# Layer 0 attention: exponentials kept in PSUM in three score buffers, and their two fp16 parts transposed by DMA instead of by TensorE

## The edit

For each tile the exponentials are now written back over the scores in PSUM. ScalarE writes their high fp16 part into SBUF in one instruction of 1024 columns, VectorE the low part in one more, and SyncE issues two DMA transposes for the tile, of 128 x 1024 fp16 each, into a ring of four buffers; TensorE no longer transposes them. A score buffer is free when the low part has been written, and there are three of them; the product with V comes two tiles later than before (LAG), into two tiles side by side, and VectorE sums them in pairs. One of the four filter products of a head on GpSimd is made by ScalarE (`middle_tap`). The zero rows are written in pieces of 128 rows, one behind the transposes of each tile. The first projections of the next batch are issued ahead of the last two products with V, and the loads for the second stage go from the second batch to the end of the attention. In the first layer norm a square root on ScalarE is replaced by logarithm and exponential as elsewhere, with one more step on VectorE. Heads 0, 1 and the last two are outside the loops, and the loops hold six heads.

```diff
+    RINGP = 4
+    LEAD, LAG = 2, 2
+    SPAN = 6
...
-        SC = [at(16 + 4 * i, S) for i in range(2)]
-        PT_hi = at(24, 2 * KB).bitcast(F16).rearrange("p (t q) -> p t q", q=P)
-        PT_lo = at(26, 2 * KB).bitcast(F16).rearrange("p (t q) -> p t q", q=P)
+        P_buf = [at(k, S) for k in (0, 4, 16, 20)]
+        P_hi = [p[:, 0:2 * KB].bitcast(F16) for p in P_buf]
+        P_lo = [p[:, 2 * KB:4 * KB].bitcast(F16) for p in P_buf]
+        PT_buf = [at(48 + 4 * i, S, space=arena) for i in range(RINGP)]
+        PT_hi = [p[:, 0:2 * KB].bitcast(F16).rearrange("p (t q) -> p t q", q=P) for p in PT_buf]
+        PT_lo = [p[:, 2 * KB:4 * KB].bitcast(F16).rearrange("p (t q) -> p t q", q=P) for p in PT_buf]
+        tap_mid = at(24, S)
         tap = at(28, S)
...
-        bank = [ctx.enter_context(nc.psum_tensor(f"bank{i}", [P, 512], F32)) for i in range(4)]
+        score_c = ctx.enter_context(nc.psum_tensor("score_c", [P, 1024], F32))
+        pv_banks = [ctx.enter_context(nc.psum_tensor(f"pv_bank{i}", [P, 512], F32)) for i in range(2)]
+        bank = [score_c[:, 0:512], score_c[:, 512:1024], pv_banks[0][:, :], pv_banks[1][:, :]]
         score_a = ctx.enter_context(nc.psum_tensor("score_a", [P, 1024], F32))
         score_b = ctx.enter_context(nc.psum_tensor("score_b", [P, 1024], F32))
-        scores = [score_a, score_b]
+        scores = [score_a, score_b, score_c]
 
         wide = [score_a[:, 0:512], score_a[:, 512:1024], score_b[:, 0:512], score_b[:, 512:1024]]
+        first_ps = [bank[0], bank[1], wide[0], wide[1]]
+        qkv_ps = [bank[0], bank[1]] + wide
+        pv_tiles = [b.rearrange("p (k n) -> p k n", n=64)[:, 0:2, 0:VW] for b in bank[2:4]]
 
...
 
+            def transpose_probs(t):
+
+                r = t % RINGP
+                sp.wait_ge(s_p_hi, t + 1)
+                if t >= RINGP:
+                    sp.wait_ge(s_pv, t - RINGP + 1)
+                sp.dma_start_transpose(PT_hi[r], P_hi[r]).then_inc(s_pt[r], 16)
+                sp.wait_ge(s_p_lo, t + 1)
+                sp.dma_start_transpose(PT_lo[r], P_lo[r]).then_inc(s_pt[r], 16)
+                if t < BLANKS:
+                    sp.dma_start(routed_dram[t * P:(t + 1) * P, :], blank).then_inc(s_blank, 16)
+
             def attention_batch(b):
 
                 sp.wait_ge(s_h0, 2 * (b + 1))
                 for g in range(G):
                     load_batch((b + 1) % B, g)
+                for t in range(b * TILES, (b + 1) * TILES):
+                    transpose_probs(t)
                 sp.wait_ge(s_att, (b + 1) * T)
                 sp.dma_start(a_dram[b], A[:, :, :]).then_inc(s_afree, 16)
...
             sp.wait_ge(s_ident, 1)
-            for x in range(NX + 1):
-                first, rows = x * REGION, REGION if x < NX else ROWS - TRASH
-                sp.dma_start(routed_dram[first:first + rows, :].rearrange("(p k) e -> p k e", p=P),
-                             blank.unsqueeze(1).to_broadcast([P, rows // P, E])).then_inc(s_blank, 16)
             for b in range(B):
                 attention_batch(b)
-                if b == 1:
-                    for n in range(2):
-                        sp.wait_ge(s_afree, 48)
-                        load_heads(n)
-                        load_rows(n)
             sp.wait_ge(s_h0, 2 * (B + 1))
             load_mod(0)
             sp.wait_ge(s_att, B * T)
+            for n in range(2):
+                load_heads(n)
+                load_rows(n)
             load_rows(2)
             load_rows(3)
             load_mod(1)
...
-                    for t in (1, 2):
-                        nc.gpsimd.tensor_scalar(tap, K_raw[:, c, t:t + S], filt_h[i][:, c, t:t + 1], None, ALU.mult)
-                        nc.gpsimd.drain()
-                        last = nc.gpsimd.tensor_tensor(Kt[i][:, c, :], Kt[i][:, c, :], tap, ALU.add)
-                        if t == 2:
+                    for t in (2, 1):
+                        if t == 1 and c == 0:
+                            pool.wait_ge(s_mid, b * NK + h)
+                            tick(0)
+                        else:
+                            nc.gpsimd.tensor_scalar(tap, K_raw[:, c, t:t + S], filt_h[i][:, c, t:t + 1], None, ALU.mult)
+                            nc.gpsimd.drain()
+                        last = nc.gpsimd.tensor_tensor(Kt[i][:, c, :], Kt[i][:, c, :],
+                                                       tap_mid if t == 1 and c == 0 else tap, ALU.add)
+                        if t == 1:
                             last.then_inc(s_kt, 1)
                         nc.gpsimd.drain()
 
...
-            def score_tile(b, h, i, qt):
-
+            def score_tile(b, h, hs, qt):
+
+                i, lt = hs % 2, hs * T + qt
                 if qt == 0:
                     pe.wait_ge(s_kt_lo, b * (H0 * C) + h * C + C)
+                if lt >= 3:
+                    pe.wait_ge(s_p_lo, b * TILES + h * T + qt - 2)
                 q = slice(qt * P, (qt + 1) * P)
                 for half in range(2):
                     ks = slice(half * N, (half + 1) * N)
                     for c in range(C):
                         for w, k in ((Q_hi, Kt_hi), (Q_hi, Kt_lo), (Q_lo, Kt_hi)):
-                            last = mm(scores[qt % 2][:, ks], w[:, c, q], k[i][:, c, ks],
+                            last = mm(scores[lt % 3][:, ks], w[:, c, q], k[i][:, c, ks],
                                       start=(c == 0 and w is Q_hi and k is Kt_hi), stop=(c == C - 1 and w is Q_lo))
                 last.then_inc(s_score, 1)
 
-            def transpose_probs(b, h, qt):
-                pe.wait_ge(s_exp, b * TILES + h * T + qt + 1)
-                for half in range(2):
-                    for k in range(4):
-                        kt = half * 4 + k
-                        last = nc.tensor.transpose(bank[half][:, k * P:(k + 1) * P],
-                                                   SC[qt % 2][:, kt * P:(kt + 1) * P], ident[:, :])
-                    last.then_inc(s_tr, 1)
-
-            def times_v(b, h, i, qt):
-
+            def times_v(b, h, hs, qt):
+
+                i, lt, r = hs % 2, hs * T + qt, qt % RINGP
+                t = b * TILES + h * T + qt
                 if qt == 0:
                     pe.wait_ge(s_vhead, b * H0 + h + 1)
-                pe.wait_ge(s_pt_lo, b * TILES + h * T + qt + 1)
+                if lt >= 4 and qt % 2 == 0:
+                    pe.wait_ge(s_sums, b * (TILES // 2) + h * (T // 2) + qt // 2 - 1)
+                pe.wait_ge(s_pt[r], 32 * (b * (TILES // RINGP) + h * (T // RINGP) + qt // RINGP + 1))
+                pv = pv_tiles[qt // 2 % 2][:, qt % 2, :]
                 for kt in range(T):
-                    mm(bank[2 + qt % 2][:, 0:VW], PT_hi[:, kt, :], V_head[i][:, kt, :],
-                       start=(kt == 0), stop=False)
-                    last = mm(bank[2 + qt % 2][:, 0:VW - D0], PT_lo[:, kt, :], V_head[i][:, kt, 0:VW - D0],
+                    mm(pv, PT_hi[r][:, kt, :], V_head[i][:, kt, :], start=(kt == 0), stop=False)
+                    last = mm(pv[:, 0:VW - D0], PT_lo[r][:, kt, :], V_head[i][:, kt, 0:VW - D0],
                               start=False, stop=(kt == T - 1))
                 last.then_inc(s_pv, 1)
 
-            def attention_head(b, h, i, last_head):
+            def attention_head(b, h, hs):
 
                 for qt in range(T):
-                    transpose_probs(b, h, qt)
-                    if qt + 2 < T:
-                        score_tile(b, h, i, qt + 2)
-                    elif not last_head:
-                        score_tile(b, h + 1, 1 - i, qt + 2 - T)
+                    if qt + LEAD < T:
+                        score_tile(b, h, hs, qt + LEAD)
+                    elif hs < H0 - 1:
+                        score_tile(b, h + 1, hs + 1, qt + LEAD - T)
                     else:
-                        transpose_first(b * G + G, qt + 2 - T)
-                    times_v(b, h, i, qt)
+                        pe.wait_ge(s_p_lo, b * TILES + (TILES - T + qt))
+                        transpose_first(b * G + G, qt + LEAD - T)
+                    if qt >= LAG:
+                        times_v(b, h, hs, qt - LAG)
+                    elif hs > 0:
+                        times_v(b, h - 1, hs - 1, T - LAG + qt)
...
                 transpose_first(0, g)
+            project_qkv(0, range(4))
             with pe.Fori(0, B) as b:
-                project_qkv(b)
+                project_qkv(b, range(4, 12))
                 pe.wait_ge(s_q_lo, (b + 1) * C)
                 pe.wait_ge(s_v, b * 4 + 4)
-                score_tile(b, 0, 0, 0)
-                score_tile(b, 0, 0, 1)
-                with pe.Fori(0, H0 // 2 - 1) as pair:
-                    for i in range(2):
-                        attention_head(b, pair * 2 + i, i, False)
-                attention_head(b, H0 - 2, 0, False)
-                attention_head(b, H0 - 1, 1, True)
-            pe.wait_ge(s_pt_lo, B * TILES)
-            pe.wait_ge(s_hT0, 4 * (B + 1))
```

(254 more changed lines are left out.)

2 lines of the change are left out of this document (1 added, 1 removed).

## What the kernel has to compute

```python
scores = jnp.einsum('bhqd,bhkd->bhqk', Q, K) / np.sqrt(dh).astype(np.float32)
x = scores.transpose(0, 2, 1, 3).reshape(b * s, h, s)
x = lax.conv_general_dilated(x, conv_w, window_strides=(1,), padding=[(KS // 2, KS // 2)], dimension_numbers=('NCW', 'OIW', 'NCW'))
x = x + conv_b[None, :, None]
scores = x.reshape(b, s, h, s).transpose(0, 2, 1, 3)
weights = jax.nn.softmax(scores, axis=-1)
out = jnp.einsum('bhqk,bhkd->bqhd', weights, V).reshape(b, s, e)
return out @ Wo.T + bo
```

## Baseline

| | |
|---|---|
| time, median of 3 runs | 3585.58 us (3584.57 to 3586.13) |
| the profiled execution's own time | 3586.34 us, span 3584.2 us |
| TensorE matmuls (PE) busy | 3230.7 us, 90% of the span |
| VectorE (DVE) busy | 2348.9 us, 66% |
| ScalarE (ACT) busy | 1944.1 us, 54% |
| GpSimd (POOL) busy | 2144.6 us, 60% |
| chain of work that ended last | PE 81%, DVE 6%, ACT 3%, issue 3%, POOL 2%, DMA 1% |
| of that chain, by line | scores L775 39%, transposes of the exponentials L784 13%, products with V L794 and L796 6% |

### Its profile

One profiled execution on the slowest core, in us unless ns is written; L12 is line 12 of the kernel. 1 busy time (PEld: TensorE's weight loads), 2 busy tenths in 40 slices (PEclk: granted clock), 3 DMA queues, 4 the chain that ended last, 5 costly groups with the idle time before them and its releaser, 6 DMA issues.

```text
span 3584.2 us, 69524 instructions
## 1 busy us (share of the span) xinstructions
PE 3230.7 (90%) x24612; PEld 2610.2 (73%) x24612; DVE 2348.9 (66%) x5100; ACT 1944.1 (54%) x3102; POOL 2144.6 (60%) x1340
## 2 busy tenths in 40 slices
PE   3999999999999899999899999878888887499990
PEld 1788888688888688888688888645555555399990
DVE  2677777677777677777677777747676766345544
ACT  2666665566666566666566666534334333266661
POOL 0788884588887388888188888311112121377766
PEclk8999999999999999999999999989999998699995
DMA  6900000000000100000000000100101000377754
GB/s 220 339 0 0 0 0 1 25 0 0 0 0 1 48 1 0 0 0 0 25 1 0 0 0 0 51 21 18 36 18 60 7 30 15 112 255 234 231 179 141
DMA packets 150089, 185.22 MB, mean 52 GB/s; under 512 B 12096, under 2 KB 123464, under 8 KB 149968
## 3 DMA queue, kind: packets, MB, share of 16 engines
q1 hardware_dynamic: 137024, 162.60, 13.9%
q0 software_dynamic: 6752, 19.94, 1.7%
q10 hardware_dynamic: 6192, 1.11, 0.2%
HBM read 114.63 MB, written 68.99 MB: 51 GB/s over the span
## 4 chain that ended last, share of the span: by engine, by line
PE 81%; DVE 6%; ACT 3%; issue 3%; POOL 2%; DMA 1%; DVEq 1%; ACTq 1%; SPq 1%; POOLq 0%
PE score_a L775 20%; PE score_b L775 19%; PE bank L784 13%; PE bank L794 4%; PE bank L873 3%; PE bank L885 2%; PE bank L796 2%; PE bank L930 2%; PE bank L947 2%; POOL work L696 1%; PE bank L1026 1%; PE bank L1028 1%; PE score_b L1028 1%; PE score_b L1026 1%; PE score_b L1027 1%
## 5 line engine op out<-in xcount | busy, mean ns | idle before, releaser
L1196 ACT ACTIVATE work<-bank 128x512 f16<-128x512 f32 x1024 | 555.6, 594 | 771.5 <-PE bank L784 771.5
L775 PE MATMUL score_a<-split 128*128 128x512 f32 x3072 | 771.8, 400 | 9.0 <-DVE work L1960 9.0
L775 PE MATMUL score_b<-split 128*128 128x512 f32 x3072 | 765.0, 398 | 0.0
L592 POOL TENSOR_SCALAR work<-work,filt_h 128x1024 f32<-128x1024 f32 x240 | 683.5, 2848 | 20.4 <-issue 20.4
L1584 DVE SCALAR_TENSOR_TENSOR work<-bank,work 128x512 f16<-128x512 f32 x1024 | 659.0, 685 | 24.3 <-ACT work L1196 24.0
L775 PEld LDWEIGHTS score_a<-split 128*128 128x128 f32 x3072 | 562.5, 190 | 118.1 <-issue 10.6
L775 PEld LDWEIGHTS score_b<-split 128*128 128x128 f32 x3072 | 558.2, 188 | 106.2
L784 PE MATMUL bank<-ident,work 128*128 128x128 f32 x4096 | 548.6, 277 | 0.1
L1566 DVE TENSOR_REDUCE bank<-score_b 128x1 f32<-128x1024 f32 x256 | 315.4, 1232 | 244.9 <-PE score_b L775 244.9
L1566 DVE TENSOR_REDUCE bank<-score_a 128x1 f32<-128x1024 f32 x256 | 315.5, 1233 | 241.6 <-PE score_a L775 241.6
L784 PEld LDWEIGHTS bank<-ident,work 128*128 128x128 f32 x4096 | 438.9, 141 | 1.8 <-ACT work L1185 1.8
(11 more groups left out here) (286 smaller groups left out, 5514.4 us busy)
## 6 DMA issues: line engine op xcount, KB each, us to landing
work<-in_L_ffn_W_dram SPq DMA_DIRECT2D x117, 512.0 KB, 4.8
routed_rows_scratch<-KV SPq DMA_DIRECT2D x8, 4352.0 KB, 30.5
work<-routed_rows_scratch SPq DMA_DIRECT2D x39, 256.0 KB, 4.4
expert_rows_scratch<-work SPq DMA_DIRECT2D x39, 256.0 KB, 4.3
X<-in_L_attn_query_dram SPq DMA_DIRECT2D x10, 512.0 KB, 8.3
heads_scratch<-work SPq DMA_DIRECT2D x4, 1024.0 KB, 5.3
arena<-heads_scratch SPq DMA_DIRECT2D x8, 512.0 KB, 4.0
arena<-in_L_attn_query_dram SPq DMA_DIRECT2D x8, 512.0 KB, 6.2
```

Source lines behind the costliest of these rows:

```text
L592: nc.gpsimd.tensor_scalar(tap, K_raw[:, c, t:t + S], filt_h[i][:, c, t:t + 1], None, ALU.mult)
L775: last = mm(scores[qt % 2][:, ks], w[:, c, q], k[i][:, c, ks], start=(c == 0 and w is Q_hi and k is Kt_hi), stop=(c == C - 1 and w is Q_lo))
L1196: nc.scalar.activation(PT_hi[:, 4 * half:4 * half + 4, :].rearrange("p a b -> p (a b)"), bank[half][:, :], ACT.Copy, scale=PSCALE).then_in ...
```

## On the chip

The edit saved 6.9% of the run time.

The kernel with the change takes 3337.86 us (median; 3334.71 to 3341.94), against 3585.07 us for the kernel before: a ratio of 0.9313, 95% interval 0.9297 to 0.9329, or 247 us less.

A forecast was written before the change was run, and what follows sets the result against it. TensorE was taken to pace the attention, its 25.4 us per head plus 2 us of stalls giving 27.5 instead of 32.7: 333 us over 64 heads, and perhaps 30 us from start and transitions, so 3225 us, range 3120 to 3470.

The forecast's parts named there:

- About 2.6 us for both: DMA queue: a tile's two 256 KB transposes take about 2.6 us at a plain store's rate, under the pace.
- the slow case that had been feared: DMA transposes: 2.3 us each, one after the other, 4.6 us per tile, kernel about 3850 us; chance of slower 0.18.
- the 5.3 us that a store four times as large took: DMA: a plain store of 1024 KB landed in 5.3 us, the rate used for the transposes.
- The floor of 3.17 us per tile: Attention, TensorE: its own work per tile without transposes, about 3.17 us; at most 471 us saved over 512 tiles.
- The stalls of 2 us per head: Attention: 2 us per head expected on TensorE's 25.4, as three engines come close to the same pace.
- the 27.5 forecast: Attention: us per head of 8 tiles after the change, instead of 32.7; 5.2 us by 64 heads, 333 us.
- GpSimd's work of about 25 us per head: GpSimd per head: products, sums and splits 22.8 us, plus some 2 us of small work.
- the queue's sum: DMA queue per tile: only the two transposes counted, about 2.6 us.
- The 30 us forecast for a shorter start and shorter transitions between batches: Outside the steady heads: transitions between batches and the shorter start give back perhaps 30 us more.

## Looking back

### Why the prediction was right, and where its sum was short

The main cause of the 247 us is the one forecast: TensorE set the pace of the attention, and the change took eight transposes per tile off it. In the chain of the kernel before they took 0.92 us of the 4.09 us from one tile's scores to the next. With eight transposes of no use put back on TensorE, and all else left as changed, the kernel took 3619.0 us against 3337.9: 281 us, more than the whole gain.

The two fp16 parts can go by DMA because their transposes just keep up: 1.24 and 1.33 us of the queue for each tile. About 2.6 us for both had been forecast, and the slow case that had been feared, 2.3 us for each, didn't come. That the size came out so well is partly luck. It was scaled from the 5.3 us that a store four times as large took from issue to landing, and by that measure a transpose takes 3.2 us and not 1.3; what agrees is the time in the queue. Nor was there much room: between 1620 and 2040 us, with the transposes almost alone on them, the 16 DMA engines were busy for 88% of the time, and between 650 and 1070 us, with zero rows, all of it.

The time forecast, 3225 us, was 113 us too low; the gain was 247 us instead of 360. The steps, one by one:

- The floor of 3.17 us per tile, TensorE's own work without the transposes, was too low. Undisturbed, it goes from tile to tile in 3.23 to 3.28 us after the change. The term that was mis-sized is the transposes. The 0.92 us of the chain reckons to the end of the last transpose; from the start of the first to the start of the next scores it was 0.83 us, and that is what went. Scores and products with V need what they needed, 3.24 to 3.26 us before. Over 512 tiles 0.83 us is 425 us at most, and not 471.
- The stalls of 2 us per head, allowed for three engines at nearly the same pace, were too few. The mean head took 28.6 us against the 27.5 forecast; over 64 heads that is about 70 us, of which the floor has a part. The kernel before, too, took a little less than the 32.7 us per head that were reckoned from its step per tile: 32.4 on average, which is some 17 us less to gain. The largest single cause shown is one that the prediction did not have at all. The maximum of a row moved from PSUM to SBUF, so the small instruction that makes the exponential's bias had two tensor inputs in SBUF and waited for GpSimd's sums of two SBUF tensors to end: 526 ns on average and up to 2461, where the kernel before took 219 every time. Rewritten with one tensor input, with the same arithmetic, it took 273 ns every time, and the kernel 3291.2 us, 46.6 us less. Of the 113 us that is about two fifths.
- This agrees with the Trainium skill, page "SBUF — State Buffer", section "Who interferes with whom": a VectorE instruction with two SBUF inputs contends with a GpSimd instruction that reads SBUF, and one with at most one SBUF input outside the two-port modes does not. The trace is narrower on one point: GpSimd's sums held the bias to their end (72 of 73), but its product with one tensor input (2.85 us) only up to 1.12 us after the product began, so that 115 of the 158 biases that began during it did not wait.
- That GpSimd's work of about 25 us per head fits was right: 24.9 us measured. With one of its products left out, 2.85 us less per head, the kernel took 3335.9 us, no change; left out beside the rewritten bias, it took 3292.2 us, again no change. GpSimd's 48% of the chain of waits was therefore not work that set the pace.
- The zero rows for the routing, of which a piece now goes through the same DMA queue behind the transposes of each of the first 288 tiles, were left out of the queue's sum. With them, a tile takes 3.34 us of the queue, above TensorE's step. In the changed kernel this does not show: heads with and without zero rows take 28.3 and 28.5 us (the first head of a batch and the one at the loop's step back left out). With the bias freed it shows, as 27.7 us against 26.8. By that, an estimate from one trace: 0.9 us by 36 heads, about 32 us of the 66 us still missing there. That the zero rows are the cause is argued; no run left them out.
- One head per batch, near the point where the loop over six heads steps back, takes 31 to 33 us after the change; no head of the kernel before does that. With the bias freed it took 31.7 to 35.6, 5 to 8 us over its neighbours, about 26 us in four batches, and with the transposes put back on TensorE it was there as well. All three engines idle there at once; what they wait for was not tried. Loading of instructions is a suspect: around that place of the third batch (1322 to 1336 us of the changed kernel) the two DMA queues that the profile names "instruction" moved eight packets in 14 us, against 44 in the 370 us from 200 to 570, while in the kernel before, whose loops hold two heads at most, no DMA moved anything in those 370 us.
- The 30 us forecast for a shorter start and shorter transitions between batches came to little: between the last heads of one batch and the first of the next 67 us instead of 73, three times 6 us, a start of the attention only 0.9 us earlier, and 10.5 us lost behind the attention. The loads for the next stage were moved there; that they cost the 10.5 us was not tried.

### What to carry to other kernels

Moving work off the engine that paces a loop is worth its time only as far as the next engine allows; sum every engine's work per step, and every entry of the DMA queue that shares it, before counting the gain. When an operand moves from PSUM to SBUF, look at every small VectorE instruction that reads it: with a second tensor input in SBUF it waited here for up to a whole GpSimd instruction, and rewriting this instruction on 128 elements took 47 us off the kernel. A large share of the chain of waits is a suspect and no proof: GpSimd had 48% here, and 172 us less work on it gained nothing, so take work away from the suspect before optimising it.

### What the runs showed of the hardware

A VectorE instruction on 128 x 1 elements with two inputs in SBUF, 0.22 us by itself, lasted up to 2.46 us, the rest of a GpSimd sum of two SBUF tensors (72 of 73 that began with or during one). Beside a GpSimd product of one SBUF tensor with a number per partition, 2.85 us long, it was held only up to 1.12 us after the product began (43 of 158). Beside an idle GpSimd it was never held (0 of 160), and with one tensor input in SBUF it took 0.27 us in all 512 cases. A DMA transpose of 128 x 1024 fp16 within SBUF held SyncE's queue for mostly 1.24 to 1.33 us and landed 3.2 us after its issue. 512 pairs of them ran beside the compute, at about 2.6 us of the queue per pair, and kept the 16 DMA engines busy for 88% of the time at one pair in 3.6 us.
